# Weaving two batches of one loop of an audio tower: one at its score matrices, the other at everything behind the attention

## The chip, the cores and the metric

The kernel runs on one core of one Trainium2 chip. The metric is the device time of one execution in microseconds (us), lower is better. The kernel before takes 3541.51 us, the median of 3 runs (3538.12 to 3544.79).

## The reference

The network has four layers, each with an attention-like part (L0 scan, L1 linear attention, L2 attention, L3 two scans) and a feed-forward part, on 4 sequences of 743 positions and 64 features. The change touches the second of the kernel's four loops, which computes two neighbouring pieces for each sequence:

- the feed-forward part of layer 0 ("f0"): four heads; each has four experts with their own query weights (`wq[n, e]`), shared keys and values, and causal softmax attention of width 16 over 743 positions. That makes 16 score matrices of 743x743. A gate softmax mixes the four expert outputs of each head. Then come a residual, a layer norm over 16 features, a small two-layer MLP with masks, a second norm and a final gate.
- the attention part of layer 1 ("a1"): linear attention with 8 heads of 4 features (softmax over positions for the keys, over features for the queries), its output projection, a norm and a GELU MLP.

## The kernel before

**Loops.** Each of the kernel's four loops runs once per sequence (`NIT` = 4, `NB` = 1). Every engine has its own program and passes the loop's body in its written order; semaphores join them. At the end of each iteration every engine arrives (`part_over`), SyncE clears the semaphores and lets all go on (`iteration_end`); TensorE issues spare matmuls (`pe_fill`, 17 per microsecond asked) while it waits. So no work of the next sequence starts before the last instruction of this one.

**The second loop's body, in stages.** A sequence has 6 tiles of 124 positions, in 2 chunks of 372 columns.

- Lead: `ffn0_*` copies the sequence's input (`fx`), transposes it, projects values, keys and the four query sets. `pe_stack`, `act_stack` and `dve_stack` split each projection into three bf16 parts and stack these on 96 partitions (`K6`, `Q6`), five steps for four heads.
- Scores and maxima: `attend_pe` makes 72 pairs of score blocks (two heads in two PSUM banks each, four pairs of banks in turn) and `attend_dve` takes each pair's row maxima (L853).
- Row maxima are split (`M3`), turned on TensorE (L775), copied by ScalarE and placed in `Q6` by three DMAs of SyncE (`attend_sp`, L821).
- Probabilities: for 36 key groups TensorE makes the transposed scores again with the maximum subtracted (L795, mask L798; three pairs of banks), ScalarE takes Exp (L840), TensorE multiplies with the values (L810); VectorE copies each finished chunk out (L874). Four probability buffers `PT` lie in `SCB`, the outputs `O0` too.
- The rest of f0, then all of a1 (`attn1_*`): a chain of short VectorE steps with transposes, small fp32 matmuls and ScalarE functions between them. Each hands over to the next engine. `pe_fill` covers TensorE's longer gaps. ScalarE asks for its function tables ahead of time by a dummy activation (`act_table`, L339).

**Around it.** In front of its idle loop GpSimd converts the expert weights of later loops in `W2N` (`tree_w`, 8 instructions) while the second loop's first iteration runs; SyncE then loads the third loop's tree weights there (L2195, L2196), ahead of the first iteration's maxima. PSUM has eight banks. The lead uses 0 to 7, the scores all of them, the rest any.

Of the kernel before, what the change touches and what calls it, by code (L numbers as in the profile page):

```python
# [18 lines left out]

# [20 lines left out]
NB = 1  # L40
# [75 lines left out]

def audio_tower(nc, x, pack, selectors, w2s, ups, out):
    ctx = ExitStack()
    with ctx:


        LOOP_OF = dict(x=0, conv=0, a0=0, sx=0, A=0, f0=1, a1=1, f1=2, f1e=2,
# [42 lines left out]
        channels = {}  # L165

        def chan(name, slots):

            if name not in channels:
                channels[name] = Channel(S(name + "_full"), S(name + "_free"), slots)  # L170
            return channels[name]
# [31 lines left out]
        otok = SCB[0:P0, 0:T * 256].rearrange("p (t n) -> p t n", n=256)  # L203
# [3 lines left out]
        ok0, gk0 = (FB[0:P0, 7 * W + i * T * 256:7 * W + (i + 1) * T * 256].rearrange("p (t n) -> p t n", n=256)  # L207
                    for i in range(2))
# [30 lines left out]
        preloads = iter(range(1, 64))  # L239
# [9 lines left out]
        kvs, kvs2 = (F[12][:, 64 * i:64 * i + 64].rearrange("p (t r) -> p t r", t=2) for i in range(2))  # L249
        Mh, kxm = F[12][0:32, 128:192], F[12][0:32, 192:448]  # L250
# [424 lines left out]
        def pe_stack(pe, tag, nt, project):  # L675


            SP = [chan(f"{tag}_stack0", pairs(4, 8)), chan(f"{tag}_stack1", pairs(2, 4))]
            project(0)
            project(1)  # L680
            for s in range(nt):
                if s + 2 < nt:
                    project(s + 2)
                pe.wait_ge(S(f"{tag}_parts"), s + 1)
                for n in range(NH):
                    C = SP[n == STACK_OF[1][0]]
                    ps, w = C.put()
                    if w > 0:
                        pe.wait_ge(C.free, w)
                    for c in range(2):  # L690
# [5 lines left out]
        def stack_copy(eng, copy, tag, s, i):  # L696

            C = chan(f"{tag}_stack{i}", None)
            for n in STACK_OF[i]:
                dst = K6[0:96, n, :] if s == 0 else Q6[0:96, (s - 1) * NH + n, :]  # L700
                ps, w = C.get()
                eng.wait_ge(C.full, w)
                copy(dst.rearrange("p (c n) -> p c n", c=2), ps[0:96, :, 0:CH]).then_inc(C.free, 1)

        def act_stack(act, tag, nt, fill):

            for s in range(nt + 1):
                if s < nt:
                    if s >= 2:
                        act.wait_ge(S(f"{tag}_parts"), s - 1)  # L710
# [1728 lines left out]
```

## Time and profile before

| | us |
|---|---|
| median of 3 runs | 3541.51 |
| profiled execution, its time | 3533.28 |
| its span in the trace | 3531.2 |
| VectorE busy, whole span | 1971.1 (56%) |
| TensorE busy, whole span, spare matmuls included | 3074.5 (87%) |
| mean granted TensorE clock, whole span | 0.899 |
| second loop, from VectorE's first copy at 396.04 to the third loop's at 1471.23 | 1075.2 |
| its third iteration, 951.82 to 1214.25 | 262.4 |

A window row of the trace gives for each engine the time it was busy in that stretch and how many instructions began there. A timeline row gives a start, a duration, the engine, the source line and what it writes from what; in brackets stands how long the engine sat idle before and what released it. A merged row (x68) covers instructions back to back.

### The profile page before, as it was taken

The numbers are of one execution on the slowest core, as the hardware profiler recorded it, in microseconds if no ns is written. First come the engines' busy times: TensorE is split into PE (matmuls) and PEld (weight loads), VectorE is DVE, ScalarE is ACT, GpSimd is POOL, SyncE is SP. The second block draws the span as 40 slices with busy tenths as digits, with TensorE's granted clock in tenths as the row PEclk, the third lists the DMA queues.
The fourth block names the chain that finished last, engine by engine and source line by source line (L and its number), as shares of the span: only waits on it lengthen the run. The fifth ranks groups of instructions, "written<-read, shape, count | busy, mean of one in ns | idle before, by whom it ended". The sixth has DMA issues, their size and how long they took to land.

```text
span 3531.2 us, 60787 instructions
## 1 busy us (share of the span) xinstructions
PE 3074.5 (87%) x25424; PEld 2107.9 (60%) x25424; DVE 1971.1 (56%) x3380; ACT 1164.5 (33%) x1832; POOL 591.7 (17%) x327
## 2 busy tenths in 40 slices
PE   7888668889879889889989998998999888888888
PEld 4555345656656656676467556646756565665756
DVE  5666882482372473454356355435634867767486
ACT  3333215225225224332022113202211535445353
POOL 3222710000000000000500230050013423314042
PEclk9999769869779769889989999898999999999999
DMA  3000010000000000000000000000000000000000
GB/s 128 5 4 0 0 47 3 2 2 1 2 2 1 2 1 2 1 1 1 0 2 1 1 1 1 1 0 2 1 1 1 1 4 1 1 4 1 4 1 3
DMA packets 11110, 21.16 MB, mean 6 GB/s; under 512 B 9449, under 2 KB 9689, under 8 KB 9945
## 3 DMA queue, kind: packets, MB, share of 16 engines
q1 hardware_dynamic: 10840, 17.29, 1.3%
q8 instruction: 203, 3.33, 0.4%
q14 instruction: 67, 0.55, 0.0%
HBM read 16.17 MB, written 0.76 MB: 5 GB/s over the span
## 4 chain that ended last, share of the span: by engine, by line
PE 47%; DVE 27%; DVEq 10%; ACT 5%; issue 5%; PEldq 2%; ACTq 1%; DMA 1%; PEld 1%; POOLq 0%; POOL 0%; SPq 0%
PE psum L353 12%; DVE mx L853 6%; PE psum L1715 5%; PE psum L1716 5%; DVEq L1945 4%; PE psum L373 4%; DVE SCB L1946 4%; PE psum L795 3%; PE psum L810 3%; PE psum L392 3%; DVEq L610 2%; DVE SCB L611 2%; ACT FB L380 2%; PE psum L1348 2%; PE psum L364 1%
## 5 line engine op out<-in xcount | busy, mean ns | idle before, releaser
L353 PE MATMUL psum<-identb 128*128 128x128 bf16 x13684 | 888.9, 232 | 39.8 <-DVE mx L853 14.3
L353 PEld LDWEIGHTS psum<-identb 128*128 128x128 bf16 x13684 | 863.8, 105 | 83.2 <-issue 49.3
L1778 POOL TENSOR_TENSOR FB<-FB 124x2048 f32<-124x2048 f32 (+4 forms) x60 | 111.6, 1861 | 2013.9 <-DVEq L1764 2007.1
L1905 POOL TENSOR_TENSOR SCB<-SCB,FB 128x744 f32<-128x744 f32 x128 | 226.0, 1766 | 550.4 <-DVE SCB L1946 534.5
L339 ACT ACT_TABLE_LOAD x120 | 154.0, 1283 | 412.1 <-SPq L2187 407.3
L853 DVE TENSOR_REDUCE mx<-psum 124x2 f32<-124x248 f32 (+2 forms) x360 | 243.9, 751 | 15.1 <-PE psum L765 14.9
L840 ACT ACTIVATE SCB<-psum 124x744 f32<-124x744 f32 x360 | 212.5, 652 | 91.0 <-PE psum L798 77.1
L762 PE MATMUL psum<-FB 96*124 96x124 bf16 (+2 forms) x720 | 195.4, 374 | 39.9 <-DVE mx L853 28.9
L1946 DVE TENSOR_TENSOR_SCAN SCB<-SCB,psum 128x743 f32<-128x743 f32 x128 | 217.8, 1701 | 9.4
L373 PE MATMUL psum<-FB,weights 64*128 64x372 f32 (+5 forms) x432 | 181.1, 564 | 38.2 <-ACTq L382 19.9
L1831 PE MATMUL psum<-SCB,weights 128*128 128x372 f32 x512 | 192.9, 500 | 15.1 <-POOL SCB L1905 15.1
L1715 PE MATMUL psum<-tree_w,FB 128*124 128x512 f32 x384 | 196.4, 592 | 0.0
L1716 PE MATMUL psum<-tree_w,FB 127*124 127x512 f32 x384 | 196.2, 591 | 0.0
L874 DVE COPY SCB<-psum 128x372 f32<-128x372 f32 x40 | 21.8, 546 | 303.8 <-PEq L815 303.8
L380 ACT ACTIVATE FB<-psum 128x372 f32<-128x372 f32 (+3 forms) x224 | 98.6, 475 | 238.2 <-PE psum L364 125.5
L762 PEld LDWEIGHTS psum<-FB 96*124 96x124 bf16 x720 | 115.7, 176 | 96.0 <-DVE mx L853 67.2
L1822 PE MATMUL psum<-Hb,selbn 96*128 96x372 bf16 (+2 forms) x512 | 107.1, 333 | 67.8 <-DVE SCB L1946 63.2
L795 PE MATMUL psum<-FB 99*124 99x372 bf16 x720 | 149.5, 301 | 13.5 <-DMA FB<-MR 8.3
L1882 ACT ACTIVATE SCB<-FB,nA 128x743 f32<-128x743 f32 x128 | 116.2, 914 | 133.2 <-DVE SCB L1946 102.3
L632 POOL TENSOR_TENSOR SCB<-SCB,FB 128x744 f32<-128x744 f32 x64 | 112.7, 1760 | 245.6 <-DVE SCB L611 245.6
L795 PEld LDWEIGHTS psum<-FB 99*124 99x124 bf16 x720 | 90.5, 136 | 104.2 <-ACT SCB L840 81.1
L373 PEld LDWEIGHTS psum<-FB,weights 64*128 64x128 f32 (+5 forms) x432 | 80.1, 201 | 117.1 <-ACTq L382 30.6
(376 smaller groups left out, 4816.4 us busy)
## 6 DMA issues: line engine op xcount, KB each, us to landing
weights<-pack_dram SPq DMA_DIRECT2D x3, 1497.0 KB, 17.9
tree_w<-selectors_dram SPq DMA_DIRECT2D x1, 2048.0 KB, 10.7
tree_w<-w2s_dram SPq DMA_DIRECT2D x1, 2048.0 KB
tree_w<-w2s_dram SPq DMA_DIRECT2D x1, 2032.0 KB
tree_w<-ups_dram SPq DMA_DIRECT2D x1, 1920.0 KB, 11.0
vtok<-x_dram SPq DMA_DIRECT2D x8, 186.0 KB
tree_w<-selectors_dram SPq DMA_DIRECT2D x1, 960.0 KB, 6.2
weights<-pack_dram SPq DMA_DIRECT2D x1, 790.0 KB, 4.3
```

Of the source, the lines that this page charges most:

```text
L353: pe.matmul(PS[:, bank, 384:512], identb[:, :], identb[:, :], start=True, stop=True)
L373: pe.matmul(ps[0:rows, 0:CH], weights, src[:, cols(c)], start=True, stop=True).then_inc(A.full, 1)
L380: act.activation(dst[0:rows, cols(c)], ps[0:rows, 0:CH], func, scale=scale, bias=bias).then_inc(A.free, 1)
L762: ins = pe.matmul(ps[0:P0, m, 0:wd], Q6[0:96, e * NH + n, tcols(i)], K6[0:96, n, kc * CH:kc * CH + wd], start=True, stop=True)
L795: ins = pe.matmul(ps[0:P0, m, 0:wd], K6[0:99, n, tcols(j)], Q6[0:99, e * NH + n, c * CH + off:(c + 1) * CH], start=True, stop=True)
L840: act.activation(PT[ku % 4][:, :, 0:wd], ps[0:P0, :, 0:wd], ACT.Exp).then_inc(SB.free, 1)
L853: dve.tensor_reduce(mx[:, e, 2 * p:2 * p + 2, kc, i], ps[0:P0, :, 0:wd], AX.X, ALU.max).then_inc(SA.free, 1)
L1715: pe.matmul(ps[0:P0, :], F[1][:, tcols(t)], W2N[:, 0, 512 * m:512 * m + 512], start=True, stop=False)
L1716: pe.matmul(ps[0:P0, :], F[2][0:127, tcols(t)], W2N[0:127, 1, 512 * m:512 * m + 512], start=False, stop=True).then_inc(M.full, 1)
L1831: ins = pe.matmul(y[:, c, 0:CH], P("ident"), RC[i % 2][:, cols(c)], start=(i == 0), stop=(i == n - 1))
L1905: pool.tensor_tensor(RC[k % 2], RS[k % 2], CS[k % 2], ALU.mult).then_inc(S(f"a3{dn}_read"), 1)
L1946: dve.tensor_tensor_scan(fl(RS[k % 2]), fl(RA[k % 2]), fl(ps), 0.0, ALU.mult, ALU.add).then_inc(S(f"a3{dn}_scanned"), 1)
```

## The change

The second loop's body is cut in two programs for each engine. `f0_*` holds lead, scores, maxima and probabilities. `m0_*` and `a1_*` hold the rest. Python generators yield a planned time before each step, and `woven` merges two programs by these times into one written order; waits and semaphores stay exact, the times order and nothing else. What runs is:

- section "first": `f0` of sequence 0 alone (on VectorE, with a wait for GpSimd's conversion placed late)
- a loop of `NIT - 1` = 3: `f0` of sequence i+1 woven with `m0`, `a1` of sequence i
- section "last": `m0`, `a1` of sequence 3 alone

In the loop f0's times are stretched by `front` (1.15 in the lead, 1.5 in the scores), those of the rest by `back` (1.28), so that the rest is written into f0's lead and scores, and the maxima and probabilities stand alone. To let both live, outputs, `ok0` and the rest's tiles (`Y`, `OT0`, `otok1`) move into `W2N`; its load moves behind the maxima of the third loop's first iteration; f0 gets PSUM banks 0 to 5 (three score pairs, two transposed-score pairs, one bank pair instead of two for three of the four heads of a stack step) and the rest banks 6 and 7. In the woven loop each score pair ends with four spare 128-column matmuls (`pace` 4) and each of the five stack steps begins with eight; `pe_fill` stands only in "first" and "last". In all f0 and rest programs of this loop the `act_table` calls are gone. `part_over` asks for 4.5 us of fill instead of 5.0 twice. The third loop uses the same helpers in their written order.

```diff
+def woven(*programs):
+    ahead = {k: next(p) for k, p in enumerate(programs)}
+    while ahead:
+        k = min(ahead, key=lambda i: (ahead[i], i))
+        at = next(programs[k], None)
+        if at is None:
+            del ahead[k]
+        else:
+            ahead[k] = max(at, ahead[k])
...
-            SP = [chan(f"{tag}_stack0", pairs(4, 8)), chan(f"{tag}_stack1", pairs(2, 4))]
+            SP = [chan(f"{tag}_stack0", slots[0]), chan(f"{tag}_stack1", slots[1])]
...
+                    if n == 0:
+                        spare(pe, ps[:, 0, :], 2 * pace)
+                        pe.wait_ge(S(f"{tag}_parts"), s + 1)
...
+        UNITS = [(i, kc) for i in range(TB) for kc in range(1 + (i >= CT))]
+        SPAN1, SPAN2, SCORES, MAXIMA, PROBS = 12.2, 1.55, 43.5, 93.5, 100.5
...
-            SA = chan(f"{tag}_score", pairs(0, 8))
+            SA = chan(f"{tag}_score", pairs(0, top))
...
+                        yield at(SCORES + SPAN1 * e + SPAN1 / 18 * (2 * u + p) - 1)
...
+                        if pace:
+                            spare(pe, ps[:, 0, :], pace - 1)
+                            ins = pe.matmul(ps[:, 0, 384:512], identb[:, :], identb[:, :], start=True, stop=True)
+                        ins.then_inc(SA.full, 1)
...
-            SB = chan(f"{tag}_scoreT", pairs(0, 6))
-            OC = chan(f"{tag}_o", singles(6, 8))
+            SB = chan(f"{tag}_scoreT", pairs(0, top - 2))
+            OC = chan(f"{tag}_o", singles(top - 2, top))
...
+            yield at(16.5)
+            act.wait_ge(S("m0_gs_sub"), 1)
+            act.activation(lg2[:, :, :], lg2[:, :, :], ACT.Exp).then_inc(S("m0_gs_exp"), 1)
...
+        def front(t):
+            return 1.15 * t if t < 43.5 else 50 + 1.5 * (t - 43.5) if t < 93 else 124.25 + 1.05 * (t - 93)
+
+        def back(t):
+            return 1.28 * t
+
+        def back_pe(t):
+            return back(t) + 0.6
...
-            with pe.Fori(0, NIT) as it:
-                ffn0_pe(pe)
-                attn1_pe(pe)
-                part_over(pe, it + (NIT + 1), (5.0,))
+            section[0] = "first"
+            straight(f0_pe(pe, natural, True, 0))
+            part_over(pe, NIT + 1, (4.5,))
+            section[0] = "both"
+            with pe.Fori(0, NIT - 1) as it:
+                woven(f0_pe(pe, front, False, 4), chain(m0_pe(pe, back_pe, False), a1_pe(pe, back_pe, False)))
+                part_over(pe, it + (NIT + 2), (4.5,))
+            section[0] = "last"
+            straight(chain(m0_pe(pe, natural, True), a1_pe(pe, natural, True)))
+            part_over(pe, 2 * NIT + 1, (5.0,))
...
-            sp.wait_ge(ups_split, 1)
-            sp.dma_start(W2N[:, 0, :], w2s[0:128, :]).then_inc(w2_in, 16)
-            sp.dma_start(W2N[0:127, 1, :], w2s[128:NODES, :]).then_inc(w2_in, 16)
             with sp.Fori(0, NIT):
                 attend_sp(sp, "f0", E0)
                 iteration_end(4)
-            with sp.Fori(0, NIT):
+            iteration_end(4)
+            attend_sp(sp, "f1", 1)
+            sp.dma_start(W2N[:, 0, :], w2s[0:128, :]).then_inc(w2_in, 16)
+            sp.dma_start(W2N[0:127, 1, :], w2s[128:NODES, :]).then_inc(w2_in, 16)
+            iteration_end(4)
+            with sp.Fori(0, NIT - 1):
                 attend_sp(sp, "f1", 1)
                 iteration_end(4)
```

## Rows read from the trace of the kernel before

**Rows 1.** Windows of the second loop's third iteration: lead, scores, maxima, probabilities, rest.

```profile
core 0: us, PE busy (x) PEld busy (x) DVE busy (x) ACT busy (x) POOL busy (x), PEclk, DMA share, GB/s
951.80:997.00 45.20, 32.73 (x199) 16.34 (x196) 26.66 (x32) 19.33 (x31) 0.00 (x0) 0.60 0.01 2
997.00:1047.70 50.70, 41.56 (x248) 29.98 (x249) 48.62 (x72) 1.03 (x3) 0.00 (x0) 0.74 0.00 1
1047.70:1055.70 8.00, 6.47 (x95) 5.94 (x92) 1.87 (x9) 0.78 (x1) 0.00 (x0) 0.86 0.05 11
1055.70:1109.50 53.80, 51.85 (x528) 27.07 (x528) 4.37 (x8) 42.49 (x72) 0.00 (x0) 1.00 0.01 1
...
1109.50:1210.70 101.20, 88.17 (x865) 72.64 (x866) 46.50 (x130) 25.31 (x49) 0.00 (x0) 0.83 0.00 1
```

**Rows 2.** Timeline of VectorE in that iteration: ends of stages, first and last waits.

```profile
951.82 0.36 DVE L2097 COPY h<-h_all 124x384 f32 x1 [3.38 <-issue]
...
996.86 0.10 DVE L845 MEMSET mx<- 124x48 f32 x1 [0.18 <-issue]
...
1049.80 0.25 DVE L863 TENSOR_SCALAR M<-m 124x96 bf16<-124x96 f32 x1
...
1061.11 0.55 DVE L874 COPY SCB<-psum 128x372 f32<-128x372 f32 x1 [11.07 <-PEq L815]
...
1110.15 0.23 DVE L981 RECIPROCAL rl<-psum 124x12 f32<-124x12 f32 x1 [0.68 <-PE psum L904]
...
1209.62 0.55 DVE L640 TENSOR_TENSOR h<-h,psum 124x384 f32<-124x384 f32 x1 [9.30 <-PE psum L392]
```

**Rows 3.** Timeline of TensorE and VectorE: iteration three and the third loop's begin.

```profile
957.84 1.42 PE L364 MATMUL psum<-weights,fx 124*64 124x124 f32 x6 [3.76 <-issue]
...
1055.69 0.37 PE L795 MATMUL psum<-FB 99*124 99x372 bf16 x1 [1.15 <-DMA FB<-MR]
...
1471.23 0.36 DVE L2104 COPY h<-h_all 124x384 f32 x1 [0.75 <-SPq L2187]
...
1476.14 0.43 PE L1397 MATMUL psum<-weights 64*64 64x128 f32 x2
```

**Rows 4.** Timeline of the first iteration: VectorE, GpSimd, SyncE, TensorE.

```profile
396.04 3.47 DVE L2097 COPY h<-h_all 124x384 f32 x1 [0.80 <-SPq L2187]
399.45 7.44 POOL L2137 TENSOR_TENSOR tree_w<-tree_w,expert_w 128x3840 f32<-128x3840 f32 x1
399.66 7.45 DVE L960 COPY fx<-sx_all 124x384 f32 x1
...
451.99 0.36 SPq L2195 DMA_DIRECT2D tree_w<-w2s_dram  x1
...
538.23 0.57 PE L795 MATMUL psum<-FB 99*124 99x372 bf16 x1 [7.13 <-DMA FB<-MR]
...
546.07 0.55 DVE L874 COPY SCB<-psum 128x372 f32<-128x372 f32 x1 [20.32 <-PEq L815]
...
593.88 0.55 DVE L874 COPY SCB<-psum 128x372 f32<-128x372 f32 x1 [7.66 <-PEq L815]
```

**Rows 5.** Timeline of TensorE inside the third iteration's probabilities.

```profile
1061.14 0.84 PE L795 MATMUL psum<-FB 99*124 99x372 bf16 x4
...
1062.67 0.84 PE L795 MATMUL psum<-FB 99*124 99x372 bf16 x4
```

**Rows 6.** Timeline of TensorE's spare matmuls at a higher and a lower clock.

```profile
1123.28 12.16 PE L353 MATMUL psum<-identb 128*128 128x128 bf16 x215
...
1194.94 5.56 PE L353 MATMUL psum<-identb 128*128 128x128 bf16 x52
```

**Rows 7.** Timeline of ScalarE: table loads.

```profile
949.19 1.28 ACT L380 ACT_TABLE_LOAD   x1 [6.16 <-SPq L2187]
958.67 1.09 ACT L380 ACTIVATE FB<-psum 64x372 f32<-64x372 f32 x2 [8.20 <-PE psum L364]
...
1124.74 1.28 ACT L339 ACT_TABLE_LOAD   x1
```

More of the change, by code:

```diff
@@ new lines, in act_stack, with high @@
+        def act_stack(act, tag, nt, fill, at):
+            def high(s):
+                act.activation(part_h[s % 2][:, :], part_x(tag, s), ACT.Identity).then_inc(S(f"{tag}_high"), 1)
+            for s in range(2):
+                yield at((4.3, 6.2)[s])
+                fill(s)
+                yield at((5.3, 7.2)[s])
+                high(s)
+            for s in range(nt):
+                for n, later in zip(STACK_OF[0], (1.1, 3.2, 5.2)):
+                    yield at(FIRST + STEP * s + later)
+                    stack_copy(act, lambda o, i: act.activation(o, i, ACT.Identity), tag, s, 0, n)
+                    if n == 0 and s + 2 < nt:
+                        yield at(FIRST + STEP * s + 2.3)
+                        act.wait_ge(S(f"{tag}_parts"), s + 1)
+                        fill(s + 2)
+                if s + 2 < nt:
+                    yield at(FIRST + STEP * s + 5.9)
+                    for i in range(2):
+                        act.wait_ge(chan(f"{tag}_stack{i}", None).full, len(STACK_OF[i]) * (s + 1))
+                    high(s + 2)
@@ L2062, in _ @@
                 part_over(act, it + 1)
-            with act.Fori(0, NIT) as it:
-                ffn0_act(act)
-                attn1_act(act)
-                part_over(act, it + (NIT + 1))
+            section[0] = "first"
+            straight(f0_act(act, natural))
+            part_over(act, NIT + 1)
+            section[0] = "both"
+            with act.Fori(0, NIT - 1) as it:
+                woven(f0_act(act, front), chain(m0_act(act, back), a1_act(act, back)))
+                part_over(act, it + (NIT + 2))
+            section[0] = "last"
+            straight(chain(m0_act(act, natural), a1_act(act, natural)))
+            part_over(act, 2 * NIT + 1)
+            section[0] = ""
             with act.Fori(0, NIT) as it:
@@ L2095, in _ @@
                 part_over(dve, it + 1)
-            with dve.Fori(0, NIT) as it:
-                dve.tensor_copy(h[:, :, :], h_all[:, bass.ds(it * T, T), :])
-                dve.drain()
-                ffn0_dve(dve, it)
-                attn1_dve(dve)
-                dve.tensor_copy(h_all[:, bass.ds(it * T, T), :], h[:, :, :])
-                part_over(dve, it + (NIT + 1))
+            section[0] = "first"
+            woven(f0_dve(dve, slice(0, T), natural), ups_guard(dve))
+            part_over(dve, NIT + 1)
+            section[0] = "both"
+            with dve.Fori(0, NIT - 1) as it:
+                this, after = bass.ds(it * T, T), bass.ds(it * T + T, T)
+                woven(f0_dve(dve, after, front), chain(m0_dve(dve, this, back), a1_dve(dve, this, back)))
+                part_over(dve, it + (NIT + 2))
+            section[0] = "last"
+            this = slice(T * (NIT - 1), T * NIT)
+            straight(chain(m0_dve(dve, this, natural), a1_dve(dve, this, natural)))
+            part_over(dve, 2 * NIT + 1)
+            section[0] = ""
             with dve.Fori(0, NIT) as it:
```

658 lines of the change are left out of this document (428 added, 230 removed).

## The prediction, made before the change was run

> **What bounds the kernel now.** I read first the windows of one iteration of the second loop [rows 1]. Each stage has another limit. In the scores VectorE is busy 48.62 of 50.7 us. In the probabilities TensorE is busy 51.85 of 53.8. In the lead and in the rest no engine is full: VectorE has 26.66 of 45.2 and 46.50 of 101.2, and what TensorE shows in the rest is to a large part spare matmuls. These two stages are chains of handovers. VectorE's waits say the same: in the lead it waits 17.0 us in 10 waits, behind the loop's begin up to the wait before L845, in the rest 49.2 us in 29 waits, the last and longest before L640 [rows 2]. So if lead, scores and rest of two sequences run into each other, VectorE's own work is what remains; that is what the weave is about.
>
> **VectorE's work, the new floor.** Counted as length less waits, so that the small gaps between dependent instructions stay in: lead 45.2 - 17.0 = 28.2; scores 48.6; maxima up to 1050.05, 2.4; rest 101.2 - 49.2 = 52.0 [rows 1, 2]. One more copy of 0.4 (`sxc`) makes 131.6 us. The plan in the diff reaches the end of the maxima at about 124, so VectorE will run behind it and the others will mostly wait for it.
>
> **One woven iteration.** VectorE begins 3.4 us after the loop turns and TensorE another 6.0 later [rows 2, 3]: 9.4, less 0.5 for the shorter fill, 8.9. The first result VectorE can use comes behind a transpose of the input and one of the outputs, 1.4 + 0.7: 2.1. Of the 131.6, 1.5 is done before that; 130.1 remain. From the maxima's end to the first probability matmul, 1055.69 - 1050.05 = 5.6 [rows 2, 3]. Probabilities 53.8. Their pairs turn in two pairs of banks instead of three. A group of full width takes TensorE 1062.67 - 1061.14 = 1.53 us, and two Exp of 0.6 to 0.7 (42.49 us in 72) [rows 1, 5] fit with little to spare. With two slots the second pair of a group waits until its own slot's Exp is done; by placing these one behind another I find TensorE late by 0.25 us in every second full group. Bounds: 0, and 0.25 in all 36 groups, 9.0; I take 3. Sum: 8.9 + 2.1 + 130.1 + 5.6 + 56.8 = 203.5, with nothing lost in the weave.
>
> Something is lost. An engine takes its instructions in the written order, so a rest step whose partner is late holds the score steps behind it. The trace has no woven order. Lower bound 0: wherever a rest step waits, a planned f0 step stands between (a pair of maxima is 0.68 us of work, three PSUM pairs are 2 us of stock). Upper bound: all of VectorE's waits of the three stages stay, 49.2 + 17.0 + 2.1 = 68. I take 10, near the lower end, since the plan stretches each handover of the rest by 1.28 while its single waits are mostly below 4 us. That is 213.5 for an iteration. The first of the three is entered without a jump: VectorE starts 0.8 after the end and TensorE 4.9 later [rows 3], 5.2 in all instead of 8.9, so 209.8. Three: 636.8.
>
> **TensorE in the woven stretch.** Reduced to full clock by the granted share [rows 1]: lead 32.73 x 0.60 = 19.6, scores 41.56 x 0.74 = 30.8; rest 88.17 less 43.0 of `pe_fill` (eight groups, of which the longest is 12.16) = 45.2, x 0.83 = 37.5. New are 72 x 4 + 5 x 8 = 328 spare matmuls of 12.16 / 215 = 0.057 us [rows 6], 18.6. Together 106.5 at full clock, against VectorE's 130. So the spare ones are hidden as long as the clock stays above 106.5 / 130 = 0.82; at half clock one costs 5.56 / 52 = 0.107 [rows 6]. This is the cover that can go, see the rivals. The removed fills cost nothing: they stood in waits.
>
> **First section.** f0 alone goes from 396.04 to 594.43 now, 198.4 us [rows 4]. Here SyncE's tree weights (451.99) are ahead of the maxima's DMAs; TensorE waits 7.13 us for these instead of 1.15, starts at a lower clock, and VectorE's wait up to the first output is 20.32 instead of 11.07 [rows 2, 3, 4]. The move to the third loop takes 9.2 away. In the third loop they stand behind the maxima's DMAs and are needed only after that iteration's experts and second attention, which hide them; with that cover gone they would cost about what they cost now, 9 us once. VectorE's first copies last 3.47 and 7.45 us beside GpSimd's conversion, which ends at the same moments [rows 4]. Two of the three small copies ahead of the lead are gone, so the input reaches TensorE 7 us earlier, but later copies will be held in the same way; gain between 0 and 9, I take 3. One bank pair for three heads, 0 to 5, I take 1; two slots in the probabilities, 3. So 198.4 - 9.2 - 3 + 1 + 3 = 190.2.
>
> **Last section.** The rest alone: 5.2 for the entry, 101.2 for the chain [rows 1], 3 for two banks where there were four (0 to 6). The tables are now loaded where the compiler puts them. A load is 1.28 us, and there are seven switches. The one automatic load that shows ran at 949.19, 9.5 us ahead of its activation, so it did not stand behind that activation's wait [rows 7]; but that is at a loop's head. Bounds 0 and 7 x 1.28 = 9.0; I take 2. With 0.8 to the third loop: 112.2.
>
> The Trainium skill (ScalarE: Activation LUTs, What ACT_TABLE_LOAD costs) puts the load right before the activation and gives 2.66 us for a switch with its drain; an estimate by it would be 7 x 2.66 = 18.6 for the last section. The rows disagree on the size: 1.28 us.
>
> **Sum.** 190.2 + 636.8 + 112.2 = 939.2 instead of 1075.2: 136.0 us less. The profiled execution (3533.28) would take 3397.3, and the median of the runs, 8.2 above it, 3405.5. The other three loops do not change.
>
> **Rivals.**
> - The weave keeps half of VectorE's 68 us of waits, 34 instead of 10, because two chains in one fixed order wait for each other. For it: TensorE's small fp32 matmuls of the rest now stand behind score pairs that wait for VectorE. Against it: in the scores VectorE always has pairs ready now [rows 1]. 3 x 24 = 72 more: 3478.
> - The loads stand on the chain: 7 more in the last section and up to 9 in each iteration, 34: 3440.
> - Nothing is lost in the weave: 3 x 10 less, 3376.
> - Slower: TensorE is granted 1.2 GHz, half clock, all through the woven stretch and becomes the bound. Then the stretch takes 106.5 / 0.5 = 213, an iteration 8.9 + 213 + 5.6 + 56.8 = 284.3, the three 849.2, the loop 1151.6: 76 more than before, 3618. It decides from a mean of 260 us for an iteration, that is a granted share of 0.56 there. For it: the lead alone has 0.60 and the scores 0.74 [rows 1]. Against it: where TensorE itself was the bound, in the probabilities, the share was 1.00 [rows 1], and an engine that binds is busy. The Trainium skill (TensorE: Matmul & The Clock Gate, What you observe and what is happening) says that throttled is the default and activity releases it; by that this rival undoes itself, and the row of the probabilities agrees.
> - The change does nothing: that would need an iteration of 259 us by chance.
>
> **How the numbers follow.** Chances: my forecast (losses of 3 to 22 us an iteration, 3385 to 3442) 0.55; half of the waits stay 0.16; loads on the chain 0.11; nothing lost 0.11; TensorE at half clock or another serial order 0.05; no change 0.02. From one execution to the next the kernel moves by 0.2%, which is also what its measurement can tell. Everything but the last two is faster by over 0.2%: 0.93, within 0.2% 0.02, slower 0.05. For 8 in 10 the range goes from 3360 (nothing lost, and the unknown slots and banks at their low ends) to 3460, which leaves out the upper half of the kept waits and the slower cases.
>
> **What would show it.** Between an iteration's begin and the maxima VectorE should be busy over 85% for some 145 us, with few waits over 2 us. TensorE's granted share there should be above 0.8; the probabilities should take 54 to 60 us, with waits for L840 in L795; three turns of 205 to 220 us from L874 to L874; no 7 us wait for the maxima's DMA in the first. If VectorE shows long waits for PSUM of the rest's matmuls, the first rival holds; if ACT_TABLE_LOAD ends VectorE's waits, the second; a share near 0.5 with TensorE busy throughout, the slower one. I would be wrong altogether if GpSimd's port or the tree weights' DMA held up something that I costed at nothing.

## The result, and the profile after

The changed kernel takes 3481.48 us, the median of 4 runs (3476.81 to 3505.69). The kernel before took 3539.82 in 4 runs beside them (3532.33 to 3544.79). The ratio is 0.9851, with a 95% interval of 0.9802 to 0.9900. It is faster by 58 us of the 136 that were forecast, and 3481.48 lies outside the range of 3360 to 3460. The change also sets `dynamic_dma_scratch_size=1024` where the program is made, which the section on the change leaves out; no run tries it by itself.

The profiled execution took 3482.02 us, with a span of 3480.2 and a mean granted clock of 0.894. The second loop begins at 395.24 and the third at 1414.72. So the second loop takes 1019.5 us, 55.7 less than before. The third loop as a whole took 4.4 us longer (1238.8 after 1234.4) without a change to its work that would explain it. Its first iteration, which now also loads `W2N`, went from 305.0 to 303.3, so the moved load is hidden as forecast. A turn, below, is one pass of the woven loop.

The boundaries are found as in [rows 2, 4]: `L947` is the `L874` of before, so its last copy ends a turn. Below is VectorE's timeline of the changed kernel, a row for each boundary. The last row is the entry of the last section.

```profile
546.02 0.54 DVE L947 COPY tree_w<-psum 128x372 f32<-128x372 f32 x1 [11.66 <-PEq L884]
...
596.82 0.55 DVE L947 COPY tree_w<-psum 128x372 f32<-128x372 f32 x1 [8.15 <-PEq L884]
...
830.59 0.55 DVE L947 COPY tree_w<-psum 128x372 f32<-128x372 f32 x1 [8.15 <-PEq L884]
...
1070.72 0.55 DVE L947 COPY tree_w<-psum 128x372 f32<-128x372 f32 x1 [8.15 <-PEq L884]
1074.81 0.36 DVE L985 COPY sxc<-sx_all 124x384 f32 x1 [3.54 <-issue]
...
1309.63 0.55 DVE L947 COPY tree_w<-psum 128x372 f32<-128x372 f32 x1 [8.15 <-PEq L884]
1310.86 0.36 DVE L1100 COPY h<-h_all 124x384 f32<-124x384 f32 x1 [0.68 <-SPq L2470]
```

| term of the sum | forecast | measured | where |
|---|---|---|---|
| first section | 190.2 | 202.1 | 395.24 to 597.37 |
| three woven turns | 209.8 + 213.5 + 213.5 = 636.8 | 233.8 + 240.1 + 238.9 = 712.8 | 597.37, 831.14, 1071.27, 1310.18 |
| last section | 112.2 | 104.5 | 1310.18 to 1414.72 |
| second loop | 939.2 | 1019.5 | |

76.0 of the 80 us that are missing are in the woven turns. Here is the third turn in stages, which stand against [rows 1]. The windows are the lead, the scores with the maxima (both with the rest woven in), from the maxima to the first probability matmul, the probabilities, and then the last section. Columns: window, then busy time and instructions of TensorE, its weight load, VectorE, ScalarE and GpSimd; granted clock; DMA share; GB/s.

```profile
1074.80:1144.30 69.50, 49.20 (x272) 26.96 (x270) 45.88 (x75) 25.19 (x42) 0.00 (x0) 0.64 0.00 1
1144.30:1244.40 100.10, 82.83 (x680) 64.47 (x680) 77.79 (x170) 19.66 (x31) 0.00 (x0) 0.86 0.00 1
1244.40:1250.50 6.10, 0.78 (x6) 0.56 (x6) 0.03 (x1) 2.07 (x2) 0.00 (x0) 0.50 0.05 12
1250.50:1310.20 59.70, 57.14 (x536) 28.63 (x537) 4.36 (x8) 43.41 (x72) 0.00 (x0) 0.94 0.00 1
1310.20:1414.70 104.50, 89.89 (x942) 73.80 (x940) 47.49 (x133) 23.55 (x41) 0.00 (x0) 0.87 0.01 1
```

The reader is to see two things. In the woven stretch neither engine is full: VectorE is busy 45.88 + 77.79 of 169.6 us, 73%, where the prediction wanted over 85%. And the probabilities, which the weave doesn't touch, run at a clock of 0.94 where [rows 1] show 1.00, behind a gap of 6.1 us at 0.50.

Where VectorE stood in that turn, first in the lead, then in scores and maxima (columns: what waited for what, us in total, times, longest):

```profile
DVE SCB L786 <- ACT SCB L751: 7.1, 1, 7.1
DVE rl L1113 <- PE psum L1008: 5.7, 4, 2.9
DVE sxc L985 <- issue: 3.5, 1, 3.5
DVE tree_w L1173 <- ACTq L411: 2.2, 1, 2.2
```

```profile
DVE mx L924 <- PE psum L829: 9.1, 7, 1.9
DVE xn L1179 <- PE psum L421: 2.5, 1, 2.5
DVE lg L1202 <- PE psum L421: 1.4, 1, 1.4
DVE tree_w L1400 <- PE psum L1255: 1.3, 3, 0.6
```

And TensorE's own waits in scores and maxima:

```profile
PE psum L822 <- DVE mx L924: 10.9, 11, 2.2
PE psum L822 <- ACTq L771: 1.0, 1, 1.0
```

Over the turn's 173.2 us from the begin (1071.27) to the maxima's end (1244.44), VectorE's waits add up to 41.3: 23.5 in the lead and 17.8 behind it. So it is occupied for 131.8, and I had forecast 131.6. The floor was right; what stands on it was not. Behind the begin the woven lead has 20.0 us of VectorE's waits, where f0's lead alone had 17.0: the weave put 19 us of the rest's work there and filled none of the waits on balance. The first line of VectorE's second group and the first of TensorE's are the same pairs seen from two sides: `L924` takes the maxima of a pair that `L822` makes. Seven times VectorE waits for a pair (9.1 us), eleven times TensorE waits for a free pair of banks (10.9 us). Neither of the two is the bound; they hold each other by turns.

### The profile page after: what moved, and what is told of

The parts are those of the page before. It is cut to its first block, busy times and chain, and to the rows that moved or that the text cites. A ratio compares the mean times of both kernels' runs of the same rounds, so it can differ in the third digit from the quotient of the medians.

```text
span 3480.2 us, 58434 instructions
## 1 busy us (share of the span) xinstructions
PE 2999.2 (86%) x24261; PEld 2015.6 (58%) x24261; DVE 1969.6 (57%) x3384; ACT 1163.8 (33%) x1792; POOL 592.8 (17%) x327
## 4 chain that ended last, share of the span: by engine, by line
PE 48%; DVE 25%; DVEq 11%; ACT 5%; issue 5%; PEldq 2%; DMA 1%; ACTq 1%; PEld 1%; POOLq 0%; POOL 0%; SPq 0%
PE psum L382 9%; PE psum L1962 5%; PE psum L1963 5%; DVEq L2192 5%; PE psum L402 4%; DVE SCB L2193 4%; DVE mx L924 4%; PE psum L879 3%; PE psum L864 3%; PE psum L421 3%; DVEq L639 2%; DVE SCB L640 2%; PE psum L1595 2%; PE psum L822 1%; PE psum L393 1%
## 5 line engine op out<-in xcount | busy, mean ns | idle before, releaser
L382 PE MATMUL psum<-identb 128*128 128x128 bf16 x11537 | 737.3, 230 | 35.5 <-issue 16.6
L382 PEld LDWEIGHTS psum<-identb 128*128 128x128 bf16 x11537 | 715.6, 104 | 73.5 <-issue 51.7
L924 DVE TENSOR_REDUCE mx<-psum 124x2 f32<-124x248 f32 (+2 forms) x360 | 252.2, 753 | 41.0 <-PE psum L829 26.0
L822 PE MATMUL psum<-FB 96*124 96x124 bf16 (+2 forms) x720 | 197.7, 356 | 54.8 <-DVE mx L924 44.3
L402 PE MATMUL psum<-FB,weights 64*128 64x372 f32 (+4 forms) x416 | 170.4, 547 | 17.2 <-ACTq L411 11.3
L864 PE MATMUL psum<-FB 99*124 99x372 bf16 x720 | 161.6, 310 | 27.2 <-DMA FB<-MR 16.7
L822 PEld LDWEIGHTS psum<-FB 96*124 96x124 bf16 x720 | 106.3, 164 | 106.1 <-DVE mx L924 77.5
L864 PEld LDWEIGHTS psum<-FB 99*124 99x124 bf16 x720 | 91.0, 138 | 131.2 <-ACT SCB L911 105.9
L2129 ACT ACTIVATE SCB<-FB,nA 128x743 f32<-128x743 f32 x128 | 116.3, 914 | 131.2 <-DVE SCB L2193 101.7
L409 ACT ACTIVATE FB<-psum 128x372 f32<-128x372 f32 (+4 forms) x200 | 88.5, 473 | 205.0 <-PE psum L393 119.0
L947 DVE COPY tree_w<-psum 128x372 f32<-128x372 f32 x32 | 17.4, 545 | 243.3 <-PEq L884 243.3
L736 PE MATMUL psum<-SCB,identb 128*32 128x372 bf16 x672 | 73.3, 446 | 83.1 <-DVEq L795 59.7
## 6 DMA issues: line engine op xcount, KB each, us to landing
tree_w<-ups_dram SPq DMA_DIRECT2D x1, 1920.0 KB, 11.3
```

The costliest lines, as they stand in the source:

```text
L382: pe.matmul(PS[:, bank, 384:512], identb[:, :], identb[:, :], start=True, stop=True)
L402: pe.matmul(ps[0:rows, 0:CH], weights, src[:, cols(c)], start=True, stop=True).then_inc(A.full, 1)
L822: ins = pe.matmul(ps[0:P0, m, 0:wd], Q6[0:96, e * NH + n, tcols(i)], K6[0:96, n, kc * CH:kc * CH + wd], start=True, stop=True)
L864: ins = pe.matmul(ps[0:P0, m, 0:wd], K6[0:99, n, tcols(j)], Q6[0:99, e * NH + n, c * CH + off:(c + 1) * CH], start=True, stop=True)
L924: dve.tensor_reduce(mx[:, e, 2 * p:2 * p + 2, kc, i], ps[0:P0, :, 0:wd], AX.X, ALU.max).then_inc(SA.free, 1)
```

## The experiments

Every edit is made to the changed kernel. In the tables "lead" runs from VectorE's `sxc` to the clearing of `mx`, "scores" from there to the end of the maxima, "probs" from there to the turn's last `L947`. The ratio is to the kernel before on the same chip. Runs of one kernel on one chip lie up to 30 us from their median, so the stages of the trace say more on small edits than the medians. One trace was kept of each kernel. First and last section, whose code most edits leave alone, are not in the table.

| kernel | median us | ratio (95%) | turns | lead | scores | probs |
|---|---|---|---|---|---|---|
| e0_as_changed | 3488.43 | 0.9890 (0.9862-0.9919) | 232.1 / 239.0 / 238.7 | 69.3 / 71.3 / 69.2 | 96.6 / 98.4 / 100.2 | 65.9 |
| e1_nospare | 3516.58 | 0.9987 (0.9958-1.0016) | 245.7 / 249.2 / 247.9 | 68.4 / 68.6 / 68.6 | 109.1 / 109.5 / 109.6 | 66.3 |
| e14_two_spare | 3490.94 | 0.9915 (0.9885-0.9945) | 235.2 / 241.0 / 240.8 | 68.8 / 69.0 / 70.1 | 99.7 / 99.5 / 101.0 | 65.6 |
| e2_serial | 3663.93 | 1.0421 (1.0357-1.0485) | 292.8 / 296.9 / 297.0 | 46 | 59.0 | 70.1 |
| e4_rest_in_scores | 3517.15 | 0.9998 (0.9974-1.0022) | 239.2 / 245.7 / 245.5 | 46.6 / 49.7 / 49.7 | 126.6 / 127.2 / 126.7 | 65.5 |
| e8_rest_in_lead | 3490.78 | 0.9917 (0.9892-0.9942) | 231.4 / 239.0 / 238.8 | 76.0 / 80.7 / 80.5 | 88.8 / 88.8 / 89.0 | 65.8 |
| e5_lead_spare | 3497.97 | 0.9911 (0.9877-0.9944) | 232.2 / 242.3 / 242.4 | 68.8 / 75.7 / 76.0 | 97.2 / 97.5 / 97.2 | 65.5 |
| e9_lead_ahead | 3492.96 | 0.9933 (0.9905-0.9961) | 235.1 / 245.5 / 244.6 | 72.5 / 77.2 / 76.7 | 96.2 / 99.1 / 98.0 | 66.3 |
| e6_no_memset | 3469.94 | 0.9789 (0.9745-0.9833) | 228.2 / 237.5 / 238.3 | 64.1 / 69.3 / 69.0 | 97.8 / 98.3 / 96.5 | 68.9 |
| e7_pairs_ahead | 3553.00 | 1.0104 (1.0055-1.0154) | 254.2 / 256.1 / 263.7 | 69.3 / 69.5 / 70.7 | 117.8 / 116.7 / 119.1 | 70.3 |
| e11_pairs_later | 3488.93 | 0.9894 (0.9862-0.9927) | 232.5 / 235.4 / 234.8 | 68.3 / 68.0 / 68.0 | 98.0 / 98.2 / 97.1 | 66.1 |
| e3_slots_fill | 3462.95 | 0.9823 (0.9791-0.9854) | 229.3 / 232.1 / 232.6 | 69.4 / 70.7 / 71.3 | 99.8 / 98.4 / 98.3 | 59.5 |
| e12_slots_fill_ones | 3442.64 | 0.9776 (0.9738-0.9815) | 222.1 / 228.8 / 228.7 | 64.1 / 69.1 / 69.0 | 97.9 / 96.5 / 96.7 | 59.4 |
| e10_best | 3504.04 | 0.9959 (0.9928-0.9990) | 242.5 / 239.1 / 249.2 | 64.1 / 59.9 / 68.0 | 116.6 / 114.7 / 116.3 | 61.1 |
| e13_all_later | 3439.15 | 0.9753 (0.9703-0.9804) | 222.2 / 230.9 / 223.4 | 64.1 / 70.0 / 63.8 | 97.8 / 97.9 / 96.4 | 59.5 |

"probs" is that of the third turn. The theories: A, two chains in one fixed order on each engine wait for each other, and that is the missing time; its rivals were the clock of TensorE, the place in which the rest lies, and the price of single pieces (slots, fill, a memset).

**e0_as_changed.** No edit, for the stages on the chips of the experiments.

> The changed kernel as it is, on this chip and beside the next ones. The runs of before spread here over 3496 to 3542 with TensorE's granted clock, so this is the number that the others are measured against. Expected ratio to before 0.985 to 0.993, 3470 to 3495.

Measured 0.9890 and 3488, as expected. The turns repeat those of the changed kernel above within 2 us.

**e1_nospare and e14_two_spare: what the spare matmuls are worth.**

```diff
-woven(f0_pe(pe, front, False, 4), ...)
+woven(f0_pe(pe, front, False, 0), ...)     # e14: 2
```

> The changed kernel without the spare matmuls of the woven loop (none in the score pairs, none in the stack steps). It takes 3481.5 us as changed, a turn of the woven loop 239. Theory A, the 32 us that a turn loses are waits made by the fixed order of two chains, TensorE is not the bound: a turn changes by less than 3 us, 3470 to 3490. Theory B, the spare matmuls themselves hold VectorE up (its maxima wait 9 us a turn for the last spare matmul of a pair): a turn is 5 to 9 us shorter, 3455 to 3466. Theory C, they keep TensorE's clock up: the granted share in scores and rest falls from 0.86 towards 0.7, a turn is 5 to 15 us longer, 3497 to 3525.

> The changed kernel with two spare matmuls a pair (and four a stack step) instead of four and eight. With four the scores' granted share is 0.86 to 0.88 and the stage 98 us, with none 0.62 and 109.5. If the share follows the number: 0.72 to 0.8, 101 to 106 us. If two are enough to hold the clock: 0.85, and the stage is 3 us shorter, 95.

The third turn's scores and maxima, first with no spare matmul, then with two for a pair:

```profile
1164.40:1274.00 109.60, 86.42 (x392) 56.29 (x391) 77.66 (x170) 19.70 (x31) 0.00 (x0) 0.62 0.00 1
```

```profile
1147.60:1248.60 101.00, 82.09 (x536) 61.02 (x536) 77.79 (x170) 19.73 (x31) 0.00 (x0) 0.75 0.00 1
```

With four the clock was 0.86, with two 0.75, with none 0.62. The stretch takes 100.1, 101.0 and 109.6 us. VectorE's busy time stays at 77.7, and its waits there are 27.8 us instead of 17.8, nearly all for TensorE. That is e1's theory C, and with two spares the share follows the number. The last section came out longer in the profile without spares (112.8), but it has the same code in nearly all kernels and goes from 104.4 to 112.8 over their profiles, so that isn't put down to the edit. The spare matmuls are no decoration: without them the change gains nothing that can be told (0.9987). Two of four already buy most of it.

**e2_serial: what the weave is worth.**

```diff
-woven(f0_pe(...), chain(m0_pe(...), a1_pe(...)))
+straight(chain(m0_pe(...), a1_pe(...), f0_pe(...)))     # ScalarE, VectorE alike
```

> The changed kernel with the woven loop's two programs one behind the other (rest of sequence i, then f0 of sequence i+1) on TensorE, ScalarE and VectorE, all else as changed. If the weave is what gives the gain: a turn takes 101 (rest) + 158 (f0) + 9 for the loop's begin + 6 for probabilities and maxima as they are now, less what overlaps, 265 to 278 instead of 239, the time 3560 to 3598, slower than before the change. If the gain came from elsewhere (the first iteration's DMA, the barriers) and the weave gives nothing: 3475 to 3490.

A turn takes 292.8 to 297.0, more than I expected: the rest, now without its fills, takes 118 us at a clock of 0.57, where [rows 1] show 101.2. Against the same code in woven order (232.1 to 239.0) the weave is worth 57 to 61 us in a turn. The mechanism holds. But this serial order is a poor one: without fills the rest is 17 us longer than before the change, the scores with their spare matmuls take 59.0 instead of 50.7, and the third iteration of the kernel before took 262.4. Against that a woven turn gains 22 to 30 us.

**e4_rest_in_scores and e8_rest_in_lead: the place of the rest.**

```diff
# e4: front, then back
+            return t if t < 43.5 else 43.5 + 2.1 * (t - 43.5) if t < 93 else 147.45 + 1.05 * (t - 93)
...
+            return 43.5 + 1.1 * t
# e8: front alone
+            return 1.6 * t if t < 43.5 else 69.6 + 1.1 * (t - 43.5) if t < 93 else 124.25 + 1.05 * (t - 93)
```

> The changed kernel with another plan and nothing else changed: the lead is planned at 1.0 with nothing of the rest in it, the whole rest is planned into the scores (these at 2.1, the rest at 1.1 from 43.5 on). Theory A, the losses come from two chains of handovers meeting in the lead, where VectorE has no stock of pairs: the lead falls to about 48 us, scores with rest take 103 us of VectorE's work and 10 to 18 of waits, a turn is 3 to 10 us shorter, 3450 to 3472. Rival, the losses are spread and each microsecond of overlap costs the same wherever it lies: VectorE is idle in the lead for 20 us again and the turn is longer by 5 to 15, 3497 to 3525.

> The changed kernel with the plan's lead stretched by 1.6 instead of 1.15 and its scores by 1.1 instead of 1.5, so that 54 instead of 39 us of the rest stand in the lead. VectorE has 27 us of own work in the lead and 20 of waits alone. If room for the handovers is what the lead lacks: the lead takes 79 us for 62 of work, scores 85 for 70, a turn is 5 us shorter. If losses come with each microsecond of overlap wherever it lies, as with the whole rest in the scores (turn 240 to 246): within 4 us of the 239 now, or longer.

The third turn's lead and scores of e4, then of e8:

```profile
1085.90:1135.60 49.70, 36.48 (x201) 16.58 (x198) 25.96 (x30) 19.72 (x31) 0.00 (x0) 0.55 0.00 1
1135.60:1262.30 126.70, 95.31 (x750) 73.98 (x750) 98.00 (x214) 25.35 (x42) 0.00 (x0) 0.84 0.00 1
```

```profile
1073.50:1154.00 80.50, 54.19 (x301) 30.08 (x298) 53.22 (x95) 27.85 (x47) 0.00 (x0) 0.62 0.00 1
1154.00:1243.00 89.00, 74.35 (x650) 56.56 (x650) 70.72 (x151) 16.70 (x26) 0.00 (x0) 0.90 0.00 1
```

In e4 the lead is almost alone and takes 49.7 us for 26 us of VectorE's work: a bare chain. The 98 us of VectorE's work behind it took 126.7. Lead and scores together are 176.4; in the changed kernel they are 169.6, in e8 169.5. From e8 to the change to e4, 7 and then 20 us of VectorE's work leave the lead for the scores, and the turn moves by 0 and 7. In both runs the rival theory came true. So more of the rest in the lead costs nothing and all of it in the scores costs 7 us: the lead isn't a bad place, and the scores are a somewhat worse one.

**e5_lead_spare: TensorE's clock in the lead.**

```diff
-if n == 0:
-    spare(pe, ps[:, 0, :], 2 * pace)
+spare(pe, ps[:, 0, :], 3 * pace)     # for every n
```

> The changed kernel with twelve spare matmuls ahead of each of the 20 stack groups of the woven lead instead of eight ahead of five of them (200 more a turn, 11 us at full clock, 21 at half). In the lead TensorE's granted share is 0.53 to 0.64. Theory, the lead is long because TensorE's steps run at 1.2 GHz: the share rises over 0.8, the lead falls from 70 us to 60 to 65, a turn is 5 to 10 us shorter. Rival, the order makes the waits and TensorE's own speed does not matter: the spare ones stand in the chain, the lead is 0 to 12 us longer.

The granted clock in the leads of the three turns was 0.85, 0.73 and 0.73, where e0 had 0.58, 0.53 and 0.59. The first lead was 0.5 us shorter than e0's, the other two 4 and 7 us longer. In a chain of handovers a spare matmul stands in front of the next real one. So e5 shows that a clock bought in this way doesn't pay; it doesn't show that TensorE's own speed is worth nothing in the lead, as it adds some 11 us of matmuls at full clock together with the faster clock.

Two turns of one kernel, e10 (below), part the two. Their program is the same and their clock is not. Second and third lead of e10, then the same twelve matmuls near the begin of each:

```profile
842.70:902.50 59.80, 43.10 (x271) 22.35 (x268) 43.21 (x73) 25.07 (x42) 0.00 (x0) 0.69 0.01 1
1082.00:1149.90 67.90, 52.43 (x268) 28.92 (x266) 43.36 (x74) 25.06 (x42) 0.00 (x0) 0.58 0.01 1
```

```profile
847.10 1.57 PE L967 MATMUL psum<-weights,FB 64*124 64x128 f32 x12
1086.46 2.90 PE L967 MATMUL psum<-weights,FB 64*124 64x128 f32 x12
```

VectorE's work is 43.2 and 43.4 us, its waits 16.1 and 24.4. The twelve matmuls ran at 2.4 GHz in one turn and at 1.2 GHz in the other, and the lead of the faster turn is 8 us shorter. e13's third and second lead differ alike, 63.8 us at 0.62 and 70.0 at 0.53. So TensorE's level does set part of the lead's length, at least where the memset is gone (e6), as in these kernels. In e10 TensorE did the same ahead of both leads: 76 spare matmuls of the fill at the turn in 4.42 us, which is full clock, then a pause of 2.6 and 2.8 us. Why it kept the level in one turn and lost it in the other stays open.

**e9_lead_ahead: f0's matmuls earlier in the lead.**

```diff
+def front_ahead(t): return front(t) - 2.0 if t < 42 else front(t)
-woven(f0_pe(pe, front, ...)      # ScalarE too
+woven(f0_pe(pe, front_ahead, ...)
```

> The changed kernel with f0's steps in the lead written 2.0 us earlier on TensorE and ScalarE against the rest's, VectorE's order as it is. In the lead VectorE waits 7 us for ScalarE's high part of the third projection, which stands behind ScalarE's copies of the rest's turned outputs, and these behind TensorE. Theory, the order on ScalarE and TensorE makes that wait: the lead falls from 69 to 72 us to 62 to 67. Rival, TensorE at 1.2 GHz is simply full (53 of 69 us busy with gaps that no order closes): the wait turns up at the rest's steps (masked outputs, gates), the lead stays within 2 us.

The lead grew by 3 to 8 us against e0, at clocks of 0.62, 0.55 and 0.53, and the 7.1 us wait (`L786` for `L751`) was still 7.4. The theory that it is a matter of f0's steps standing too late fell; the rival had the lead within 2 us and missed as well.

**e7_pairs_ahead and e11_pairs_later: the order inside the scores.**

```diff
-yield at(SCORES + SPAN1 * e + SPAN1 / 18 * (2 * u + p) - 1)
+yield at(SCORES + SPAN1 * e + SPAN1 / 18 * (2 * u + p) - 2.2)     # e11: - 0.3
```

> The changed kernel with each score pair written 2.2 planned us ahead of its maximum on TensorE instead of 1.0 (3.3 stretched instead of 1.5, so that three pairs can stand in PSUM before a block of the rest's matmuls, where it is about one and a half now); nothing else changed. In scores and rest VectorE waits 17.8 us, 9.1 of it for pairs. Theory, the written order makes these waits: those for pairs fall below 4, that stage falls from 98 to about 93 us, a turn is 4 to 6 us shorter. Rival, TensorE's work (80 us busy of 98) is the bound there: the waits move to the rest's matmuls and the stage stays within 1.5 us.

> The changed kernel with each score pair written 0.3 planned us ahead of its maximum on TensorE instead of 1.0. Written 2.2 ahead, scores with rest took 118 us instead of 98, TensorE waited 20 us for free banks instead of 11. Theory A, TensorE's queue standing before a full PSUM with a rest step behind it is the loss: its 11 us shrink to under 6, the stage falls to 90 to 96. Theory B, both sides bind and 1.0 is near the best place: TensorE's waits shrink but VectorE's for pairs grow over 15, the stage is 98 to 104.

e7 is the clearest experiment, and neither theory had expected it. TensorE has the same instructions, and only the score pairs have moved in its written order, by 1.2 us of planned time: the scores took 119.1 instead of 100.1 us. Its third turn in the window, then TensorE's waits in it, then VectorE's:

```profile
1179.60:1298.70 119.10, 92.87 (x680) 71.15 (x680) 77.52 (x170) 19.58 (x31) 0.00 (x0) 0.74 0.00 1
```

```profile
PE psum L822 <- DVE mx L924: 20.1, 21, 2.3
```

```profile
DVE tree_w L1400 <- PE psum L1255: 8.3, 4, 2.7
DVE fx L1468 <- PE psum L1325: 6.4, 1, 6.4
DVE mx L924 <- PE psum L829: 6.2, 6, 2.2
DVE tree_w L1406 <- PE psum L1265: 3.4, 2, 2.9
```

The pair that f0 wants to make ahead has no free bank, as there are three pairs of banks. TensorE waits for one 21 times (20.1 us) instead of 11. Behind the pair stands the rest's next matmul, and VectorE waits for it. Two lines of TensorE and then the line of VectorE that it holds up:

```profile
1223.63 0.53 PE L822 MATMUL psum<-FB 96*124 96x372 bf16 x2 [0.84 <-DVE mx L924]
...
1224.31 1.10 PE L1255 MATMUL psum<-weights,FB 64*124 64x256 f32 x2
```

```profile
1225.45 0.42 DVE L1400 TENSOR_TENSOR tree_w<-psum,weights 124x256 f32<-124x256 f32 x1 [1.87 <-PE psum L1255]
```

The waits for `L1255` went from 1.3 us in 3 to 8.3 in 4, the one for `L1325` from 1.0 to 6.4. Not all of this is waiting for banks: ahead of `L1325` TensorE wasn't idle for more than 0.2 us at a time, it made score pairs with their spare matmuls first. VectorE's waits for pairs went down, from 9.1 to 6.2. TensorE's granted clock was also lower, 0.74 instead of 0.86, and its busy time 10 us longer. That alone doesn't make the 19 us, as e14's scores took 101.0 us at 0.75, with 144 spare matmuls fewer. The Trainium skill (PSUM — Partial Sum Buffer, Engine vs sequencer instructions) says that the queues of VectorE and ScalarE are strict FIFO and that matmuls start and complete in program order; the trace agrees, the rest's step waits with the pair ahead of it.

e11 goes the other way and gives 0.9894 against e0's 0.9890 (another chip): no difference that can be told, though its second and third turn are 3.6 and 3.9 us shorter in the trace. Neither theory holds in its form: in the third turn TensorE's waits for a bank stayed at 11.0 us, VectorE's for pairs went from 9.1 to 11.3, and the stage took 97.1 us. So fewer waits of TensorE for banks is not what a later place buys. The change's place, -1, is near the flat end; ahead of it the price is steep.

**e3_slots_fill: three slots and the fill for the probabilities.** Wide slots need bank 6, so TensorE waits for the rest's last output first.

```diff
+wide = section[0] == "both"
+if wide:
+    Y2 = chan("a1_out", None); pe.wait_ge(Y2.free, Y2.n_put)
-SB = chan(f"{tag}_scoreT", pairs(0, top - 2))
+SB = chan(f"{tag}_scoreT", pairs(0, 6 if wide else top - 2))
-OC = chan(f"{tag}_o", singles(top - 2, top))
+OC = chan(f"{tag}_o", singles(6, 8) if wide else singles(top - 2, top))
...
-woven(f0_pe(pe, front, False, 4), ...)
-part_over(pe, it + (NIT + 2), (4.5,))
+woven(f0_pe(pe, front, True, 4), ...)
+part_over(pe, it + (NIT + 2), (4.5, 3))
```

> The changed kernel where the woven loop's probabilities use banks 6 and 7 too (three pairs for the transposed scores, as before the change), TensorE fills the gap between maxima and probabilities with spare matmuls (1.5 and 4.0 us, as before the change), and the fill at the turn goes to bank 3. If the 59.7 us of probabilities against 53.8 are two slots (3.5, from 14.0 instead of 13.2 us an expert) and a begin at half clock (2.3): probabilities 54 us, a turn 5 to 6 us shorter, 17 in all. If they are longer for another reason, such as operands at another place in memory, they stay 59.7 and the time stays.

From the third turn's maxima to its last copy, first the changed kernel, then e3:

```profile
1244.40:1310.20 65.80, 57.92 (x542) 29.20 (x543) 4.39 (x9) 45.48 (x74) 0.00 (x0) 0.90 0.01 2
```

```profile
1235.30:1294.80 59.50, 56.62 (x609) 31.58 (x610) 4.34 (x9) 44.55 (x74) 0.00 (x0) 1.00 0.01 3
```

6.3 us come back in this stage, 6 in each turn, and the clock is 1.00 throughout. Whole turns are 2.8, 6.9 and 6.1 us shorter than e0's. The two edits were made together, so how the 6.3 divide is read from the trace: the spacing of the output copies, 4.35 + 9.68 = 14.03 an expert against 4.04 + 9.11 = 13.15 in the kernel before, gives 4 x 0.88 = 3.5 for the slots; about 2.3 of the probabilities and 0.4 of the gap ahead of them are left for the start at half clock. The first matmul of the stage, `L864`, takes 0.54 us in the changed kernel and 0.37 in e3.

**e6_no_memset: a single step of VectorE.** The ones in `K6` are written in the first section and left standing after it.

```diff
-dve.memset(K6[96:99, :, :], 1.0)
+if section[0] != "both":
+    dve.memset(K6[96:99, :, :], 1.0)
```

> The changed kernel without the memset of K6's three rows of ones in the woven loop (the rows keep their ones from the first section, as nothing else writes there now). It is 2.5 us of VectorE's work and stands between two of the rest's handovers, after which TensorE waits 3.6 us. If the lead is bound by VectorE's work, a turn is 2.5 us shorter. If a delay there is multiplied by the handovers behind it, 4 to 6. If another chain (ScalarE, TensorE's projections) sets the lead, less than 1.

The leads became shorter by 5, 2 and 0 us, at clocks of 0.64, 0.59 and 0.55. A step of 2.5 us at the head of the chain is worth twice its length in one turn and nothing in another. As the granted clock of the lead differs too, what the step is worth by itself isn't shown. The median is 18 us under e0's, three times what the turns give; its four runs lie between 3443 and 3497 us, so it is not used.

**Versions put together.** e10 is e3 with e6 and e7, e12 is e3 with e6, e13 is e3 with e6 and e11.

> All that shortened a turn together: three slots and the fill between maxima and probabilities (6.3 a turn measured), no memset in the woven loop (2 a turn), score pairs 2.2 ahead (0 to 5 a turn). Sum 8 to 13 a turn, 25 to 40 in all: 3445 to 3465, ratio to before 0.976 to 0.981. If the pieces cover the same waits it stays at the 3463 of the slots and the fill alone.

> The changed kernel with three slots and the fill between maxima and probabilities (measured 6.3 us a turn) and without the memset of ones in the woven loop (0 to 5 a turn measured). Independent: turns of 224 to 231, ratio to before 0.979 to 0.982, 3450 to 3460. If they cover each other: the 0.9823 of the first alone.

> The same with the score pairs written 0.3 ahead instead of 1.0. By theory A a further 2 to 8 us a turn less than with 1.0, by theory B 0 to 6 more.

e10 carries e7's loss (scores 116.3) and missed its forecast for that. e12's turns are as forecast for independent pieces, its ratio slightly better. e12 and e13 beat both the kernel before and the changed one. e13 is the fastest with 0.9753, but beside e12's 0.9776 the intervals overlap.

## Why the prediction was partly right and partly wrong

**The floor and the mechanism: right, the bound: not.** VectorE's own work is as forecast (131.8 measured, 131.6 forecast), and running two sequences into each other removes waits: 57 us or more a turn against the serial order of the same code (e2), 22 to 30 against the kernel before. But VectorE doesn't bind the woven turn, it is busy 73% of it.

**What the weave loses: wrong by 22 us in the third turn, and this is the step that failed.** "I take 10, near the lower end". Begin to maxima took 173.2 us where the sum had 141.1 + 10 = 151.1. So the loss is 32.1, against 30 and 33 in the turns before. The first rival, half of the 68 us kept, had 34. That its time of 3478 lies 3.5 from the measured one is partly luck: the first section was 11.9 too low, the last 7.7 too high, and the 8.2 us put between profile and median were not there.

My reason for the low end was that wherever a rest step waits, a planned f0 step stands between, and that three pairs of banks are a stock. e7 shows that this is wrong as a rule: the steps stand between on each engine, but each engine's order is fixed, and a wait of one chain can be a wait of both. When TensorE runs ahead the three pairs are used up, and then the stock is a wall. This is shown for the scores, and for a place further ahead than the one forecast; of the changed kernel's own waits no edit took away the greater part.

What makes the 32.1 us is shown in parts only. e8 and e4 show that moving the rest gains nothing, and all of it in the scores costs 7. e9 shows that an earlier place in the lead doesn't help, e1 that more is lost when TensorE is slower. In the lead TensorE's level counts, which my sum had at nothing as long as the spare matmuls were hidden: with one and the same program e10's lead took 59.8 us at 0.69 and 67.9 at 0.58. How much of the changed kernel's 20 us of waits in the lead (0.64 in that turn) a full clock would give back was not tried by any edit that leaves the chain as it is. Nor is it shown that each separate handover costs what the waits list says.

**TensorE hidden: right in the scores, not in the lead.** I wanted a clock above 0.82. It was 0.86 in scores and maxima and 0.64 in the lead, 0.77 over both; "above 0.8" for the whole stretch was missed. The spare matmuls of the scores paid for themselves all the same (e1, e14).

**From the maxima to the first probability: right in size, with a side effect missed.** 6.1 us against 5.6. But this gap had a fill before and had none after, and the probabilities then began at half clock: the last 2.3 us of the 59.6, where I had 56.8. The two slots cost 3.5 where I took 3 (e3).

**First section: 11.9 too low.** The `W2N` load's move did what was forecast: VectorE waits 11.66 us up to the first output instead of 20.32 [rows 4], 8.7 gained where I took 9.2. The gain of 3 from the earlier start was a loss of 5.0: the lead took 81.5 us instead of 76.5. VectorE's timeline of the changed kernel, then GpSimd's:

```profile
407.16 4.11 DVE L788 SCALAR_TENSOR_TENSOR SCB<-SCB,weights 128x744 bf16<-128x744 bf16 x1
411.34 10.16 DVE L791 CAST SCB<-SCB 128x744 bf16<-128x744 f32 x1
421.58 8.83 DVE L793 SCALAR_TENSOR_TENSOR SCB<-SCB,weights 128x744 bf16<-128x744 bf16 x1
...
434.36 9.40 DVE L788 SCALAR_TENSOR_TENSOR SCB<-SCB,weights 128x744 bf16<-128x744 bf16 x1
```

```profile
406.58 3.90 POOL L2422 CAST expert_w<-tree_w 128x3840 bf16<-128x3840 f32 x1
410.72 10.38 POOL L2424 TENSOR_SCALAR tree_w<-expert_w,weights 128x3840 f32<-128x3840 bf16 x1 [0.24 <-issue]
421.25 8.37 POOL L2426 TENSOR_TENSOR tree_w<-tree_w 128x3840 f32<-128x3840 f32 x1
```

`L788` takes 0.99 us when GpSimd is idle. Here the steps end 0.8, 0.4 and 0.8 us after GpSimd's: 411.27 after 410.48, 421.50 after 421.10, 430.41 after 429.62. An earlier start only put other steps in the same place. The single bank pair for three heads, which I took at 1, lies in the same 5.0 and isn't parted from it. I had said that later copies would be held and still took a gain. The Trainium skill (SBUF — State Buffer, SBUF: two separate sides) says that VectorE and GpSimd share a port pair that one of them holds for a whole instruction, and that a VectorE instruction with two SBUF inputs is among those held up by a GpSimd instruction that reads SBUF; the trace agrees, with 8.83 and 9.40 us for what takes 0.99. The scores of this section took 55.2 us instead of 50.8, which I had costed at nothing: they have three pairs of banks instead of four, and a clock of 0.62 instead of 0.70. Which of the two it is was not tried.

**Last section: too high by 7.7.** 104.5 against 112.2, and under the low end of my own bounds (5.2 + 101.2 + 0.8 = 107.2). The same code took up to 112.8 in other kernels' profiles, so one profile doesn't settle the size; why it varies is open. ScalarE's table loads mostly ran ahead of the wait of their activation, so the rival in which they all stand on the chain (3440) is out. One did stand on it, between two activations near the end of the section:

```profile
1403.72 1.28 ACT L409 ACT_TABLE_LOAD   x1
1405.02 1.03 ACT L409 ACTIVATE tree_w<-psum,weights 128x372 f32<-128x372 f32 x2
```

The activation starts 0.02 us behind the load. VectorE's longest wait, which follows, is 10.4 us where the kernel before had 9.30 [rows 2].

**The other cases.** The slower case (TensorE at half clock all through) did not come: 0.86 in the scores. But e1 and e7 show how near the gain is to nothing: without spare matmuls the kernel is no faster than before, and with an order 1.2 us off it is 1% slower. I had given no gain and a loss together 0.07.

## What to carry to other kernels

When two chains of handovers are woven into fixed orders, forecast the floor of the fullest engine plus about half of the waits that the chains had alone (32 of 68 us in this one case), until a trace of a woven order says otherwise. Place an item that needs a limited slot no earlier than the slot comes free: a little later cost nothing here, early holds up everything written behind it. Before an experiment is read as "the clock doesn't matter", look for two turns of one program that had different clocks. When a fill is removed from a gap, charge the stage after the gap for starting at half clock.

## What the runs showed of the hardware

- The granted clock of the scores followed the spare matmuls in them: 0.62, 0.75 and 0.86 with none, two and four for a pair.
- The same program can get another clock from one turn of a loop to the next: e10's second and third lead had 0.69 and 0.58, and took 59.8 and 67.9 us.
- The steps of VectorE that are held beside GpSimd's conversion include `SCALAR_TENSOR_TENSOR` with two inputs in SBUF (4.11 to 9.40 us for 0.99), not only copies and casts.
- The same kernel's time follows its mean granted clock: two executions of the kernel before had 0.911 and 3496 us, 0.895 and 3542 us. With this spread a few runs can't tell 0.2%, though I had assumed that they could; the intervals here are 0.2 to 0.6% to either side.
